# An attention and routed-FFN block on one core: front transfers, turn and tail in another order, two blocks normalised by ScalarE

## The chip, the core and the metric

The kernel runs on one core of a Trainium2 chip. The metric is the device time of one execution in microseconds (us). The engines are named as the profile names them: PE (TensorE), PEld (its weight loads), DVE (VectorE), ACT (ScalarE), POOL (GpSimd) and SP (the engine that issues most DMAs). All take their instructions in order and wait on semaphores.

## The reference

```python
h = layernorm(x) * (1 + ca) + sa                     # x: 2 x 1024 x 128
qkv = h @ c_attn_w.T + c_attn_b                      # 16 heads of 8
q_lat, k_lat, v_lat = q @ q2l_w.T + q2l_b, k @ kv2l_w.T + kv2l_b, v @ kv2l_w.T + kv2l_b   # 32 latents
q_lat, k_lat = rope(q_lat), rope(k_lat)
att = softmax(causal((q_lat @ wqk_w.T + wqk_b) @ k_lat.T * 32 ** -0.5))
x = x + ga * ((att @ v_lat) @ l2o_w.T + l2o_b, heads joined) @ cproj_w.T ...
h = layernorm(x) * (1 + cb) + sb
scores = h @ w_router; the 512 best of 1024 tokens of a batch get h + sigmoid(score) * ffn(h), the others h
x = x + gb * that                                    # ffn: gelu(h @ W1 + b1) @ W2 + b2, 512 wide
```

`ca`, `sa`, `ga`, `cb`, `sb`, `gb` come from `silu(c) @ wmod`, six rows of 128 for each of the two batches.

## The kernel before, in words

**Units.** The 16 heads of each batch are taken four at a time: NU = 8 units, units 0 to 3 for batch 0. A unit's softmax has two passes over its scores. In the first, `max_scores` (L1250, 38 items a unit, numbered m) forms queries x keys, adds the causal mask to the diagonal tile by a product of `identb` and `maskb` (L1265), and DVE reduces each item to row maxima (`row_max`, L895). After item 26 all the maxima of the second half of the queries are there: `row_minima` (L903) combines them and splits them into a high and a low part, `turn` (L1270) transposes them on PE, ACT copies them and sends them by DMA into two extra rows of the query operand (`turned`, L517). In the second pass, `scores` (L1278) uses these 98 rows, ACT takes the exponential (`exps`), POOL clears what lies above the diagonal (L762) and `values` (L1290) multiplies by the values. This pass has NC = 12 chunks: 8 for query half 1, then 4 for query half 0.

**The order of the work** is written by `plan()` (L117). While unit t is in its second pass, PE also does the first pass of unit t + 1 and the projections of unit t + 2, and POOL rotates (`rotate`, L678: two products by a table and a sum) and splits (`k_low`, L687) the latents of unit t + 2. `MAX_AT` says in which chunks a unit's first pass lies, `PREP` where the projections, `ROPE_STEP`, `KH_STEP` and `KL_STEP` after which chunk POOL rotates, ACT writes the high part of the keys (`k_high`, L495) and POOL their low part. Unit 0's first pass has no unit to lie beside: it is `PRE` (L156), `NM_PRE` items with unit 1's projections put `BEHIND` some of them, and then come the chunks. In `PRE` `turn` of unit 0 stands behind item 26, and ACT does `k_high(1, 0)` just ahead of `turned`.

**Operands through DRAM.** Queries and keys are written by engines to `parts`, sent to DRAM by `stage(u, a, half)` (two DMAs, 768 KB; a = 0 queries, a = 1 keys) and read back head by head into `stack[u % 2]` by `load_keys` and `load_first_queries` (768 KB each). The raw q and k of all heads of a 512-token block go to `q8_scratch` by `store_q8(i)` (1 MB) and come back as `s8` for one unit by `load_s8(u)` (three DMAs of 256 KB). `q8` lies in the memory of `stack[1]`, so unit 1's first queries and keys may be loaded only when all four `store_q8` have landed. All of these are issued by SP, one after the other, in the order of L396 to L424. w2g, the second FFN weight, is loaded there too, twice.

**The front.** Blocks of 512 tokens are taken in the order 1, 0, 2, 3. For each, DVE takes the statistics (`norm_stats`), ACT the square root (`deviation`), DVE normalises into `zn` (`normalise_first`, L813: four instructions of 128 columns and a reciprocal), PE transposes, ACT modulates, PE projects (`project_block`, L1142), ACT and DVE split q and k (`qk_high`, `qk_low`), and DVE adds the bias to the values (`v_copy`, L839). ACT also builds the diagonal matrices (`diagonals`) from which `rows` makes broadcast rows in PE products.

**The tail.** Of the last two blocks of tokens the second layer norm, the router, the FFN and the ranking are in the hand-written list `TAIL` (L76), which every engine walks in the same order. A name in it means that item's instructions on each engine that has any: "f1" one of the FFN's first-layer products on PE, "gelu" its activation on ACT, "router" the score product and ACT's copy, "compare" PE's small transposes and DVE's comparisons, "z" the second norm, "zT" its transpose and ACT's modulation, "res" a product into the block's own bank. ACT's functions lie in tables: square root, gelu and exponential each need a table load when the one before was another.

## Time and profile before

| | us |
|---|---|
| median of 3 runs (lowest, highest) | 455.72 (454.58, 457.77) |
| the profiled execution, its own time | 454.58 |
| its span, first to last instruction | 452.8 |

The profile is of the execution that took 454.58 us: 452.8 us of span and 1.8 us around it. Times in the rows below are us from the span's start unless they are marked ns. The page's first part gives busy time, share of the span and instruction count of each engine; its second cuts the span in 40 slices of 11.3 us, with PE's granted clock in tenths. A row of the timeline is: start, us, engine, line, operation, output and inputs, partitions x elements, count, and in brackets the idle time ahead of it with what ended it. A row of the chain of waits is: start, us, engine and line, or DMA.

### The profile page before, as it was taken

What the parts mean: (1) busy time and instruction counts of PE and PEld (TensorE: products, weight loads), DVE (VectorE), ACT (ScalarE), POOL (GpSimd) and SP (SyncE); (2) the same over time, 40 slices, a digit from 0 to 9 for tenths busy, and PEclk for the clock granted to TensorE, in tenths of its full rate; (3) what the DMA queues carried; (4) which work ended last, traced back from release to release, by engine and by line L of the source; (5) the groups of instructions that cost most, each with busy time, mean ns of one, the idle gap of its engine ahead of it and who ended that gap; (6) DMA issues with size and microseconds to landing.
All of it is one profiled execution on the core that took longest, in us unless ns stands there. A gap on an engine that the chain in (4) does not pass through costs nothing.

```text
span 452.8 us, 7182 instructions
## 1 busy us (share of the span) xinstructions
PE 401.7 (89%) x2394; PEld 232.0 (51%) x2394; DVE 303.7 (67%) x667; ACT 262.7 (58%) x394; POOL 189.2 (42%) x195
## 2 busy tenths in 40 slices
PE   3897856979999999999999999999978988999786
PEld 2454524445555554555555455555554544475456
DVE  6889893428947775875777587577757960822683
ACT  3266441735656767666666866666555757836270
POOL 3300584632647468377745637474500243012000
PEclk9999985559999999999999999999999999999999
DMA  8179799953871495379249537921860000001001
GB/s 264 67 234 324 186 297 282 275 148 108 252 202 71 140 292 129 130 218 274 80 140 286 136 120 219 274 90 69 269 153 1 0 3 4 1 1 48 0 1 47
DMA packets 26803, 66.07 MB, mean 146 GB/s; under 512 B 2256, under 2 KB 7152, under 8 KB 23568
## 3 DMA queue, kind: packets, MB, share of 16 engines
q1 hardware_dynamic: 24144, 54.41, 39.6%
q10 hardware_dynamic: 2624, 11.21, 9.5%
q8 instruction: 20, 0.33, 0.3%
q14 instruction: 15, 0.12, 0.1%
HBM read 34.94 MB, written 30.41 MB: 144 GB/s over the span
## 4 chain that ended last, share of the span: by engine, by line
PE 65%; DMA 14%; DVE 6%; ACT 6%; issue 5%; ACTq 2%; SPq 2%; DVEq 0%
PE ps L1261 17%; PE ps L1300 16%; PE ps L1286 13%; DMA operands<-parts 6%; DMA q_scratch<-stack 4%; PE ps L1379 3%; PE ps L1316 3%; PE ps L1247 3%; PE ps L1265 3%; DMA extra<-in_vmap 2%; DVE pm L899 2%; ACT probs L507 2%; PE ps L1241 2%; ACT rope L484 2%; DMA stack<-operands 1%
## 5 line engine op out<-in xcount | busy, mean ns | idle before, releaser
L899 DVE TENSOR_REDUCE pm<-ps 128x1 f32<-128x512 f32 (+3 forms) x304 | 189.8, 658 | 81.7 <-PE ps L1265 62.7
L507 ACT ACTIVATE probs<-ps 128x1024 f32<-128x1024 f32 (+1 forms) x192 | 151.1, 810 | 98.0 <-PE ps L1286 97.2
L1261 PE MATMUL ps<-stack 96*128 96x512 f32 (+3 forms) x384 | 136.7, 405 | 15.7 <-DMA stack<-operands 4.9
L1286 PE MATMUL ps<-stack 98*128 98x512 f32 (+3 forms) x384 | 115.9, 391 | 1.5 <-ACT probs L507 1.0
L1261 PEld LDWEIGHTS ps<-stack 96*128 96x128 f32 x384 | 70.9, 200 | 80.4 <-issue 69.1
L682 POOL TENSOR_TENSOR rope<-rope,tables 128x512 f32<-128x512 f32 x56 | 70.8, 1275 | 77.7 <-ACT rope L484 77.6
L762 POOL TENSOR_SCALAR_AFFINE_SELECT probs<-probs 128x512 f32<-128x512 f32 x64 | 40.8, 637 | 138.0 <-ACT probs L507 138.0
L1300 PE MATMUL ps<-probs,vu 128*32 128x512 f32 (+3 forms) x768 | 82.7, 502 | 2.5 <-ACT oc L537 2.4
L1286 PEld LDWEIGHTS ps<-stack 98*128 98x128 f32 x384 | 67.7, 199 | 16.5 <-issue 7.2
L484 ACT ACTIVATE rope<-ps,consts 128x512 f32<-128x512 f32 x56 | 37.9, 686 | 19.5 <-PE ps L1241 14.7
L1265 PE MATMUL ps<-maskb,identb 128*128 128x128 bf16 (+2 forms) x176 | 47.3, 269 | 0.0
L685 POOL TENSOR_TENSOR rope<-rope 128x512 f32<-128x512 f32 x28 | 35.7, 1274 | 2.2
L1241 PE MATMUL ps<-s,wsplit 96*128 96x512 f32 x64 | 29.5, 482 | 2.4 <-DMA s<-q_scratch 2.4
L1265 PEld LDWEIGHTS ps<-maskb,identb 128*128 128x128 bf16 x176 | 18.0, 102 | 25.7 <-issue 20.5
L1300 PEld LDWEIGHTS ps<-probs,vu 128*32 128x32 f32 x768 | 15.4, 108 | 21.0 <-issue 13.5
L1247 PE MATMUL ps<-rope,weights 128*128 128x512 f32 x30 | 19.0, 721 | 1.1 <-DVE rope L1050 0.9
L492 ACT ACTIVATE parts<-ps,bqk 128x512 fp32r<-128x512 f32 x16 | 11.0, 688 | 14.6 <-PE ps L1247 14.2
L891 DVE SCALAR_TENSOR_TENSOR parts<-ps,bqk,parts 128x512 fp32r<-128x512 f32 x16 | 12.0, 750 | 10.1 <-ACT parts L492 10.0
L690 POOL TENSOR_TENSOR parts<-rope,parts 128x512 fp32r<-128x512 f32 x14 | 17.9, 1280 | 0.0
L1241 PEld LDWEIGHTS ps<-s,wsplit 96*128 96x128 f32 x64 | 13.1, 213 | 8.1 <-issue 4.1
L1316 PE MATMUL ps<-late,weights 128*128 128x512 f32 x32 | 15.2, 608 | 1.7 <-ACT late L575 0.9
L1379 PEld LDWEIGHTS ps<-w2g,parts 128*128 128x128 f32 x128 | 14.6, 192 | 1.6 <-issue 0.8
(161 smaller groups left out, 358.0 us busy)
## 6 DMA issues: line engine op xcount, KB each, us to landing
operands<-parts SPq DMA_DIRECT2D x32, 512.0 KB, 3.0
stack<-operands SPq DMA_DIRECT2D x20, 768.0 KB, 7.2
stack<-operands ACTq DMA_DIRECT2D x12, 768.0 KB, 7.3
operands<-parts SPq DMA_DIRECT2D x32, 256.0 KB, 3.4
s<-q_scratch SPq DMA_DIRECT2D x21, 256.0 KB, 4.7
q_scratch<-stack SPq DMA_DIRECT2D x4, 1024.0 KB, 8.7
xs<-in_x SPq DMA_DIRECT2D x4, 256.0 KB, 6.9
tables<-in_tables SPq DMA_DIRECT2D x1, 1024.0 KB, 7.3
```

What stands on the lines that cost most here:

```text
L484: nc.scalar.activation(rope_tile(u, a, half, rot), ps[:, BANK["proj", n, u], :], ACT.Identity, bias=bias).then_inc(proj_ev, 1)
L507: nc.scalar.activation(probs[:, c % RING, 2 * pair:2 * pair + 2, 0:w], E[pair][:, :, 0:w], ACT.Exp).then_inc(exp_done, 1)
L682: nc.gpsimd.tensor_tensor(r, r, table[:, 512 * half:512 * half + 512], ALU.mult).then_inc(rope_step, 1)
L685: nc.gpsimd.tensor_tensor(plain, plain, rotated, ALU.add).then_inc(rope_done, 1)
L762: nc.gpsimd.affine_select(out=p, in_=p, compare_op=ALU.is_ge, fill=0.0, base=0, pattern=[[0, G], [1, 128]], channel_multiplier=-1).then_in ...
L899: nc.vector.tensor_reduce(pm[v % 2][:, i // 4, i % 4, j:j + heads, part], ps[:, BANK["max", m, v], 0:heads * w].rearrange("p (j n) -> p j ...
L1241: mm(bank_free("proj", n, u), wsplit[:, 2 * a + rot, :], s8[:, a, 512 * half:512 * half + 512], start=True, stop=True).then_inc(proj_mm, 1)
L1247: mm(bank_free("wqk", ph, u), wqk, rope_tile(u, 0, half, 0), start=True, stop=True).then_inc(wqk_mm, 1)
L1261: ins = mm(bank[:, j, :], st[0:SR, 0, i // 4, j0 + j, 128 * (i % 4):128 * (i % 4) + 128], st[0:SR, 1, part, j0 + j, 0:w], start=(j == 0), ...
L1265: ins = mm(bank[:, :, w - 128:w], identb[:], maskb[:].rearrange("p (o n) -> p o n", o=1).to_broadcast([128, heads, 128]), start=False, sto ...
L1286: ins = mm(E[pair][:, n, 0:w], st[0:SR + 2, 1, k // 4, j, 128 * (k % 4):128 * (k % 4) + 128], st[0:SR + 2, 0, q, j, off:512], start=True, ...
L1300: ins = mm(O[32 * j:32 * j + 32, off:512], vu[t % 2][:, k, j, :], probs[:, c % RING, j, 0:w], start=(k == 0), stop=(c in LAST), skip_group ...
```

## The change

1. **SP's order** of front transfers: unit 0's second query half is staged and its keys loaded ahead of `load_s8(1)`; unit 1's queries are staged and `load_s8(2)` issued ahead of the wait for all `store_q8`; the loads of w2g come behind unit 1's keys.
2. **The front on ACT.** For blocks 2 and 3 DVE computes only rstd and -mean x rstd (`moments`), ACT normalises (`normalised`, four activations) and ACT copies the values out (`values_out`); their bias is put into the bank by a product of one row of ones with the bias row. `rows(0)` moves into `PRE`, `diagonals(3)` behind `modulated(3)`.
3. **The turn** of unit 0 moves behind item 29, `NM_PRE` from 31 to 35 items, and unit 1's first pass begins in chunk 2 instead of 3. The second part of `row_minima` is a second reduction instead of a copy of the first one's result.
4. **Steps.** `k_high` of key half 1 comes after chunk 4 instead of 5, `k_low` of it in chunk 5 instead of 6, and within a chunk POOL does `k_low` ahead of `rotate`.
5. **The mask** operands `identb` and `maskb` are F32R instead of BF16.
6. **The tail** is in another order, with an early load of gelu's table.

```diff
-KH_STEP = {5: 1, 7: 0}
-KL_STEP = {6: 1, 8: 0}
+KH_STEP = {4: 1, 7: 0}
+KL_STEP = {5: 1, 8: 0}
-NM_PRE = NM_END[0] + 4
-MAX_AT = {0: (0, 2), 1: (3, NC - 1), **{...}}
+NM_PRE = NM_END[0] + 8
+MAX_AT = {0: (0, 2), 1: (2, NC - 1), **{...}}
-BEHIND = {2: [("rows", 1, 0)], 4: [("rows", 2, 0)], ... NM_END[0] - 1: [("turn", 0, 0)]}
+BEHIND = {1: [("rows", 0, 0)], 3: [("rows", 1, 0)], 5: [("rows", 2, 0)], ... NM_END[0] + 2: [("turn", 0, 0)]}
-TAIL = [..., ("zT", 2), ("router", 2), ("z", 3), ("f1", 8), ("compare", 1), ("f1", 9), ("f1", 10), ("zT", 3), ("f1", 11),
-        ("router", 3), ("compare", 2), ("gelu", 8), ("res", 2), ("f1", 12), ("gelu", 9), ("f1", 13), ("gelu", 10),
-        ("f1", 14), ("gelu", 11), ("f1", 15), ("res", 3), ("f2", 2), ("gelu", 12), ("gelu", 13), ("gelu", 14),
-        ("gelu", 15), ("weights", 1), ("rank", 1), ("fin", 2), ("f2", 3), ("fin", 3)]
+TAIL = [..., ("zT", 2), ("z", 3), ("tanh", 0), ("router", 2), ("f1", 8), ("zT", 3), ("f1", 9), ("compare", 1), ("gelu", 8),
+        ("router", 3), ("f1", 10), ("gelu", 9), ("compare", 2), ("f1", 11), ("gelu", 10), ("res", 2), ("f1", 12),
+        ("gelu", 11), ("f1", 13), ("gelu", 12), ("f1", 14), ("gelu", 13), ("f1", 15), ("gelu", 14), ("res", 3),
+        ("f2", 2), ("gelu", 15), ("weights", 1), ("rank", 1), ("fin", 2), ("f2", 3), ("fin", 3)]
-        identb = sb("identb", [128, 128], BF16)
-        maskb = sb("maskb", [128, 128], BF16)
+        identb = sb("identb", [128, 128], F32R)
+        maskb = sb("maskb", [128, 128], F32R)
             stage(0, 1, 0)
+            stage(0, 0, 0)
+            load_keys(0, 0)
             sp.wait_ge(q8_out[0], 32)
             load_s8(1)
-            load_keys(0, 0)
-            stage(0, 0, 0)
+            store_q8(2)
             load_first_queries(0, 0)
-            for i in BLOCKS[2:]:
-                store_q8(i)
+            store_q8(3)
+            for half in HALVES:
+                stage(1, 0, half)
+            load_s8(2)
+            sp.wait_ge(q8_out[1], 32)
+            for half in HALVES:
+                load_first_queries(1, half)
+            for half in HALVES:
+                stage(1, 1, half)
+            for half in HALVES:
+                load_keys(1, half)
             for b in range(B):
                 sp.dma_start(w2g[:, b], d["w2"]).then_inc(ffn_in, 16)
-            sp.wait_ge(q8_out[1], 32)
-            for u in range(1, NU):
+            for u in range(2, NU):
...
+            def normalised(i):
+                act.wait_ge(moments_done, AT[i] - 1)
+                for n in range(4 * i, 4 * i + 4):
+                    ins = nc.scalar.activation(zn[:, n, :], xs[:, n, :], ACT.Identity, bias=shift[:, n:n + 1],
+                                               scale=rstd[:, n:n + 1])
+                ins.then_inc(zn_late, 1)
...
             deviation(3)
+            normalised(2)
             qk_high(0, 0)
             qk_high(0, 1)
+            modulated(2)
             diagonals(0)
-            modulated(2)
-            diagonals(3)
             k_high(0, 0)
+            normalised(3)
             qk_high(2, 0)
             qk_high(2, 1)
-            rows_out(0)
+            values_out(2)
             q_high(0, 1)
             modulated(3)
+            diagonals(3)
             qk_high(3, 0)
             qk_high(3, 1)
+            values_out(3)
...
                     if t + 2 < NU:
+                        if c in KL_STEP:
+                            k_low(t + 2, KL_STEP[c])
                         if c in ROPE_STEP:
                             rotate(t + 2, *ROPE_STEP[c])
-                        if c in KL_STEP:
-                            k_low(t + 2, KL_STEP[c])
...
-                nc.vector.tensor_copy(nms[:, half, 0], nm[:, half]).then_inc(nm_step, 1)
+                nc.vector.tensor_reduce(nms[:, half, 0].rearrange("p j i -> p i j"), pm[v % 2][:, half], AX.X, ALU.max,
+                                        negate=True).then_inc(nm_step, 1)
...
+            moments(2)
             parts_out(1)
-            normalise_first(2)
+            moments(3)
             parts_out(0)
             rotate_first(1, 0)
             rotate_first(0, 0)
             k_low_first(0)
-            normalise_first(3)
...
+                if i >= 2:
+                    pe.wait_ge(memsets, 7)
+                    mm(bank.rearrange("p (t c) -> p t c", c=C), ones[0:1, :],
+                       bvb[0:1, :]...to_broadcast([1, 4, C]), start=True, stop=False, skip_group_check=True)
```

## Rows read from the trace of the kernel before

**Rows 1.** The page: busy time of each engine, and PE's clock.
```profile
PE 401.7 (89%) x2394; PEld 232.0 (51%) x2394; DVE 303.7 (67%) x667; ACT 262.7 (58%) x394; POOL 189.2 (42%) x195
...
PEclk9999985559999999999999999999999999999999
```

**Rows 2.** Timeline of PE, front.
```profile
49.10 0.71 PE L1241 MATMUL ps<-s,wsplit 96*128 96x512 f32 x2
...
53.86 2.01 PE L1261 MATMUL ps<-stack 96*128 96x512 f32 x5 [1.98 <-DMA stack<-operands]
...
68.00 0.39 PE L1274 MATMUL ps<-consts,nms 128*32 128x128 f32 x1 [4.71 <-DVE nms L914]
...
73.36 0.66 PE L1261 MATMUL ps<-stack 96*128 96x384 f32 x1 [1.83 <-DMA stack<-nmT]
```

**Rows 3.** Timeline of PE, the first unit.
```profile
92.88 1.11 PE L1261 MATMUL ps<-stack 96*128 96x128 f32 x4 [2.47 <-DMA stack<-operands]
...
118.50 0.66 PE L1261 MATMUL ps<-stack 96*128 96x128 f32 x4
```

**Rows 4.** The chain that ended last, at the first unit: start, us, what.
```profile
74.41 12.26 DMA operands<-parts
```

**Rows 5.** Timeline of SP, front.
```profile
42.54 2.58 SPq L363 DMA_DIRECT2D s<-q_scratch  x3
45.16 0.58 SPq L388 DMA_DIRECT2D stack<-operands  x1
...
69.38 0.69 SPq L382 DMA_DIRECT2D operands<-parts  x1
```

**Rows 6.** The page: DMA issues, KB of one, us to landing.
```profile
stack<-operands SPq DMA_DIRECT2D x20, 768.0 KB, 7.2
...
s<-q_scratch SPq DMA_DIRECT2D x21, 256.0 KB, 4.7
```

**Rows 7.** Timeline of POOL, front.
```profile
50.47 2.50 POOL L682 TENSOR_TENSOR rope<-rope,tables 128x512 f32<-128x512 f32 x2 [33.57 <-ACT rope L484]
```

**Rows 8.** Timeline of ACT, front.
```profile
66.72 0.62 ACT L499 CAST parts<-rope 128x512 fp32r<-128x512 f32 x1 [3.17 <-POOL rope L685]
...
68.71 1.26 ACTq L529 DMA_DIRECT2D stack<-nmT  x1
```

**Rows 9.** Timeline of DVE, front.
```profile
62.59 0.74 DVE L891 SCALAR_TENSOR_TENSOR parts<-ps,bqk,parts 128x512 fp32r<-128x512 f32 x1
```

**Rows 10.** The chain that ended last, in a middle unit.
```profile
178.19 0.91 PE ps L1247 x2
179.11 0.47 PE ps L1286 x2
...
179.89 0.99 PE ps L1300 x8
```

**Rows 11.** Timeline of POOL, the same unit.
```profile
196.68 1.27 POOL L685 TENSOR_TENSOR rope<-rope 128x512 f32<-128x512 f32 x1
...
198.52 1.28 POOL L690 TENSOR_TENSOR parts<-rope,parts 128x512 fp32r<-128x512 f32 x1
```

**Rows 12.** Timeline of ACT, the same unit.
```profile
199.13 1.94 ACT L507 ACTIVATE probs<-ps 128x1024 f32<-128x1024 f32 x2 [0.52 <-PE ps L1286]
```

**Rows 13.** Timeline of PE, the same unit.
```profile
205.00 1.07 PE L1300 MATMUL ps<-probs,vu 128*32 128x512 f32 x8 [0.34 <-ACT oc L537]
```

**Rows 14.** Instructions by line and shape: busy us, mean ns of one, idle before.
```profile
L1261 PEld LDWEIGHTS ps<-stack 96*128 96x128 f32 x384 | 70.9, 200 | 80.4 <-issue 69.1 <-DMA stack<-operands 6.8
...
L1265 PEld LDWEIGHTS ps<-maskb,identb 128*128 128x128 bf16 x176 | 18.0, 102 | 25.7 <-issue 20.5
```

**Rows 15.** The chain that ended last, in the tail.
```profile
430.11 0.79 ACT late L575
...
433.56 1.28 ACT L547
...
435.60 3.70 PE ps L1316 x8
```

More of the change, by code:

```diff
@@ L105 @@
 ROPE_STEP = {1: (0, 1), 2: (0, 0), 3: (1, 1), 5: (1, 0)}
-KH_STEP = {5: 1, 7: 0}
-KL_STEP = {6: 1, 8: 0}
-NM_PRE = NM_END[0] + 4
-MAX_AT = {0: (0, 2), 1: (3, NC - 1), **{v: (NC * (v - 1) + 1, NC * v - 1) for v in range(2, NU)}}
+KH_STEP = {4: 1, 7: 0}
+KL_STEP = {5: 1, 8: 0}
+NM_PRE = NM_END[0] + 8
+MAX_AT = {0: (0, 2), 1: (2, NC - 1), **{v: (NC * (v - 1) + 1, NC * v - 1) for v in range(2, NU)}}
 STEP_COST, COPY_COST, HIGH_COST, JOB_COST, LATE_COST, MAX_COST = 400, 600, 600, 650, 800, 90
@@ L167 @@
     "scores", "values")] + [("norm", 1, NU - 1)])})
-BANK["rows", 0, 0] = 4
 T_BANK, QK_BANK, V_BANK = (1, 0, 4, 5), ((0, 2), (7, 1), (0, 2), (7, 1)), (6, 4, 6, 4)
@@ L417, in _ @@
                     load_s8(u + 1)
-                if u == 1:
-                    for half in HALVES:
-                        load_first_queries(u, half)
                 for half in HALVES:
@@ L571, in late @@
                     nc.scalar.activation(warm[:], epsc[:, 0:1], ACT.Sqrt)
+                elif kind == "tanh":
+                    nc.scalar.activation(warm[:], epsc[:, 0:1], ACT.Gelu_apprx_tanh)
                 elif kind == "zT":
@@ L815, in normalise_first, with moments @@
                 normalise(i, zn).then_inc(zn_done, 1)
+            def moments(i):
+                q = slice(4 * i, 4 * i + 4)
+                dve.wait_ge(std_done, AT[i] + 1)
+                then(nc.vector.reciprocal(rstd[:, q], std[:, q]))
+                nc.vector.scalar_tensor_tensor(out=shift[:, q], in0=mv[:, q, 0], scalar=-1.0, in1=rstd[:, q],
+                                               op0=ALU.mult, op1=ALU.mult).then_inc(moments_done, 1)
             dve.wait_ge(silu_e, 1)
@@ L1062, in parts_out @@
                 qk_low(i, 1)
[L1063 removed]
+                if i < 2:
+                    v_copy(i)
             first_low(1, 0)
@@ L1127, in transposes @@
             def transposes(i):
-                pe.wait_ge(zn_done, AT[i] + 1)
+                pe.wait_ge(*((zn_done, AT[i] + 1) if i < 2 else (zn_late, AT[i] - 1)))
                 bank = bank_free("T", i, 0, bank=T_BANK[i])
@@ L1323, in late @@
                     return
-                if kind in ("gelu", "sqrt"):
+                if kind in ("gelu", "sqrt", "tanh"):
                     return
@@ L1417, in _ @@
             pe.wait_ge(memsets, 9)
-            rows(0)
             map_q(0, 1)
```

25 lines of the change are left out of this document (18 added, 7 removed).

## The prediction

> **What bounds the kernel now.** I read the page first. PE is busy for 89% of the span, and its clock is full except in the slices from 57 to 102 us, where it falls to about half [rows 1]. So there are two regimes. From about 93 us on PE is the bound, unit after unit. Before that it stands and waits, and the timeline of PE says for what: 1.98 us for unit 0's keys, 4.71 us for the turn, 1.83 us for the turned rows [rows 2], 2.47 us for unit 1's keys [rows 3]. The chain of waits, which I read next, runs through DMAs there; its longest piece is 12.26 us in which unit 1's keys are staged behind everything else in SP's queue [rows 4]. The end of the front is thus the moment when unit 1's keys have landed, 92.88 us [rows 3]. What comes after is PE work that must be done in any case, so an edit of the front is worth what it moves this moment, less the PE work that is then still left to do. The tail is a third regime, a relay between PE and ACT [rows 15].
>
> **1. The front: transfers and the turn.** In the trace of before s8 for unit 1 is issued at 42.54 and unit 0's keys at 45.16 [rows 5]. PE uses the first at 49.10 without a wait, and is released by the second at 53.86 [rows 2]. Both go through the same queue, and they came in the order of their issue. So the keys took 53.86 - 49.10 = 4.8 us of the queue, with the query stage behind them. The change puts the query stage and the keys ahead of s8. The keys then come in time and the wait of 1.98 us goes. But s8 now has 1.5 MB ahead of it that it hadn't; I take the same 4.8 us, which puts it at 53.9. PE's first projection of unit 1 still stands behind item 6, where PE arrives at about 49. It now waits there some 5 us, and all later row maxima are queued behind that wait. DVE, which is 0.7 us ahead thanks to the work given to ACT, runs dry.
>
> POOL's rotations for unit 1 start on these projections, at 50.47 before [rows 7], so at about 55. They run nearly without a break; I take 1 us off for a gap in them that closes (an estimate). `k_high(1, 0)` waits for the fourth, at 66.72 before [rows 8], so at about 70.5. ACT does it just ahead of `turned`, whose DMA was issued at 68.71 [rows 8]; it goes out at about 71.5. The scores, which this DMA released 4.65 us later at 73.36 [rows 2, 8], start at about 76.2. The turn's own wait of 4.71 us is filled by three items, but what is behind it was waiting for ACT and DMA anyway: it is worth nothing here.
>
> Now unit 1's keys. Its last query part was written at 63.33 [rows 9], and that comes 4.8 us later, less the part of PE's wait for the keys that DVE felt (an estimate of 1.1 of the 1.98 us, as it had items in store): 67.0. Before, SP issued the last query stage only at 69.38 to 70.07 [rows 5], since it stood behind the stores of the last two blocks and w2g; now the stage goes out at 67.0 to 67.9. Behind it come the same transfers as before: three of s8 for unit 2, two of queries, four of staged keys, two of keys. From 70.07 to 92.88 these took 22.8 us. So unit 1's keys land at 67.9 + 22.8 = 90.7, 2.2 us earlier. The wait for s8 of unit 2 goes too, which lies ahead of that moment and counts for nothing.
>
> What is left to do then is more. Unit 1's first pass now begins with chunk 2, and its first item stands ahead of chunk 2's scores. PE waits for the keys with chunk 2 undone: two pairs of scores 0.94, the map 0.91, the values 0.99 [rows 10] and a projection of about 0.2, 3.0 us. Front: -2.2 + 3.0 = +0.8 us. Below, everything of s8's delay is recovered and the clock is full sooner: -7. Above, the delay of 4.8 us passes through: +5.
>
> **2. Blocks 2 and 3 on ACT, and the bias product.** DVE loses about 3 us of work in the front and ACT gains as much, on a path where `q_low(0, 1)` still waits for ACT. The first row maximum starts some 0.7 us earlier, in front of the 5 us wait that swallows it. 0. The second reduction in `row_minima` is off PE's path in every unit: 0. Without that cover each could show 0.5 us.
>
> **3. The steps of the middle units.** POOL's fourth rotation of a unit ended at 196.68 + 1.27 = 197.95, and then came `k_low`, 1.28 us [rows 11]. The change puts `k_low` of half 1 ahead of that rotation. Its `k_high` is put ahead of two exponentials of chunk 5, which come about 0.5 us later, and POOL's clearing with them. So the rotation ends 1.3 to 1.8 us later. ACT's `k_high` of half 0, after chunk 7, waits for it, and the two exponentials of chunk 8 are queued behind, at 199.13 before, when they had themselves waited 0.52 for PE [rows 12]. They come at about 200.1. From there ACT runs without a gap through the turned rows and their DMA to the copy of the accumulated output, for which PE already waits 0.34 at 205.00 [rows 13]. So ACT is 1.0 us late at a place where PE has no slack. The keys' own stage doesn't come earlier, as SP issues it behind the other half's. Bounds for a unit: 0, if ACT catches up, and 1.3, the whole `k_low`. I take 0.5, nearer to 0, since POOL and ACT are idle for 58% and 42% of the span [rows 1]. Six units have it: +3.0 us (0 to 7.8).
>
> **4. The mask.** 176 masks are added. A BF16 weight load took 102 ns, one of the other type 200 ns [rows 14]. The load runs beside the product ahead of it, mostly one of 512 columns. The product itself is short, and four of 128 columns of the other type took 0.51 us up to the next row, 0.13 each [rows 3], so no penalty for few columns is to be seen. I take 0. The bounds are 176 x 0.098 = +17 us, if every load stands open, and -4 us (an estimate: 0.02 us each, a sixth of those 0.13), if like types follow each other better.
>
> The page "TensorE: Matmul & The Clock Gate" of the Trainium skill says, in "Weight-path perf modes", that the fast weight load is on for 128 weights of a type other than FP32. That rule speaks against this edit, and the trace agrees with it, 102 ns against 200. By it alone the sum would be 17 us worse; by the row's place beside a long product it isn't.
>
> **5. The tail.** The chain leaves PE twice: from 430.1 to 430.9 for ACT's modulation, 0.79, and from 432.9 to 435.6 for ACT's copy, gelu's table, 1.28, and the first gelu [rows 15]. In the second stretch PE does 1.2 us of other products. So it stands for 0.8 + 2.7 - 1.2 = 2.3 us, and some 0.2 go at its restarts. In the new order the table is loaded right after the last square root, while PE is in the router product, block 3's transpose is followed by f1 products that are ready, and the gelus start eight products earlier. I find nothing on PE that is late next. Tail: -2.5 us (-3.5 to -1).
>
> **The sum.** Against the profiled execution, 454.6 us (452.8 of span, 1.8 around it): +0.8 + 0 + 3.0 + 0 - 2.5 = +1.3, so 455.9 us. The median of the runs, 455.7, is 1.1 above this execution, so a median of the changed kernel may lie as much above.
>
> **Rivals.**
> - *The front pays in full.* s8 for unit 1 comes nearly in time, as the queue is idle for moments now. Then the chain of part 1 starts 4.8 us earlier, and unit 1's keys land at 85.9. The time is 455.9 - 4.8 = 451.1, and about 449 if PE's clock comes back sooner. For it: SP's issue alone takes 2.58 us for s8 [rows 5]. Against it: 7.2 us from issue to landing for keys [rows 6]. Chance 0.30.
> - *The delay on ACT never reaches PE.* Part 3 is 0: 452.9. For it: PE waits only 0.34 there. Chance 0.20.
> - *Slower: the rotation that comes late.* Each of six units pays the whole 1.3 us and chunk 8 to 10 drag unit t + 1's first pass with them: 455.9 + 6 x 0.8 = 460.7. It decides from where ACT's `k_high` waits over 1 us for POOL in every unit. Chance 0.12.
> - *Slower: mask loads stand open.* Half of them do: +8.6, 464.5. For it: PEld's idle time ahead of masks is nearly all "issue" [rows 14], so they are not pulled far ahead. Chance 0.06.
> - My forecast, 455.9 (451 to 460 by itself): 0.32.
>
> **How the numbers follow.** A measurement of this kernel tells about 1% from no change, 4.6 us: 450.0 and 459.1 are the bounds. Faster: two thirds of the first rival, a quarter of the second, a tenth of the forecast, 0.28. Slower: most of the two slower rivals and a little of the forecast, 0.20. Same: 0.52. The range for 8 in 10 is 447 to 462. Below it lies a front that pays with the tail's best; above it the masks.
>
> **What would show it.** Right, if PE's first L1241 of unit 1 waits 4 to 5 us for s8 near 54, scores start near 76, L1261 of unit 1 is released by DMA near 90.7, ACT's L499 waits about 1 us for POOL in units 0 to 5, a unit is some 0.5 us longer, and the gelu table is loaded near 426 with no PE wait over 0.5 us after it. Wrong, if s8 waits under 2 us, or if the units are shorter than before: then the masks gained, or the steps.

## The result and the profile after

The changed kernel takes 468.96 us (median of 12 runs, 461.44 to 475.14), beside 455.66 us of the kernel before on the same chip (12 runs, 449.46 to 466.39). The ratio is 1.027, with a 95% interval of 1.019 to 1.034. The forecast was 455.9 us, and its range ended at 462: it is slower, by more than the range allowed. The ratio and its interval are of the undisturbed executions of both kernels, and the profiled one after, of 468.38 us with a span of 466.3, is not among them: it has 20.5 us at the lower clock in unit 6, where a second profile, of 463.36 us in experiment 1, has 3.4.

The page of the changed kernel, against [rows 1]:

```profile
PE 410.6 (88%) x2398; PEld 253.1 (54%) x2398; DVE 300.0 (64%) x659; ACT 263.9 (57%) x405; POOL 189.3 (41%) x195
...
PEclk9999685599999998999999999999965999999999
```

PE is busy 9 us longer although it has only 4 instructions more, and its granted clock has a new dip in the slices from 338 to 361 us. Busy time of PE grows when the clock is at its lower level (1.2 in place of 2.4 GHz). So part of the loss is waits, and part is what the clock does after them.

The timeline of PE in the front, against [rows 2]:

```profile
54.35 1.22 PE L1285 MATMUL ps<-s,wsplit 96*128 96x512 f32 x2 [5.06 <-DMA s<-q_scratch]
...
72.77 0.39 PE L1318 MATMUL ps<-consts,nms 128*32 128x128 f32 x1 [2.83 <-DVE nms L949]
...
84.04 0.76 PE L1305 MATMUL ps<-stack 96*128 96x512 f32 x1 [7.52 <-DMA stack<-nmT]
```

The wait for s8 stands where it was forecast, at 54.35, and is 5.06 us long. The row maxima (L1305, before L1261) no longer wait for keys, as they did at 53.86 [rows 2]. But the turned rows release PE only at 84.04, 8 us later than forecast. The timelines of ACT and of SP say why, against [rows 8] and [rows 5]:

```profile
71.49 0.62 ACT L519 CAST parts<-rope 128x512 fp32r<-128x512 f32 x1 [3.20 <-POOL rope L710]
...
73.48 1.26 ACTq L549 DMA_DIRECT2D stack<-nmT  x1
```

```profile
71.42 0.99 SPq L395 DMA_DIRECT2D stack<-operands  x2
...
84.28 2.18 SPq L390 DMA_DIRECT2D stack<-operands  x2
```

Before, the 16 KB of turned rows were issued at 68.71 [rows 8], 4 us ahead of unit 1's first queries (768 KB each). Now they are issued at 73.48, 2 us behind them, and take about 10 us in place of 4.65.

In a middle unit, POOL and ACT, against [rows 11, 12]:

```profile
197.37 1.28 POOL L715 TENSOR_TENSOR parts<-rope,parts 128x512 fp32r<-128x512 f32 x1
198.60 2.52 POOL L707 TENSOR_TENSOR rope<-rope,tables 128x512 f32<-128x512 f32 x2
201.20 1.29 POOL L710 TENSOR_TENSOR rope<-rope 128x512 f32<-128x512 f32 x1
...
205.64 1.27 POOL L715 TENSOR_TENSOR parts<-rope,parts 128x512 fp32r<-128x512 f32 x1
```

```profile
202.52 0.62 ACT L519 CAST parts<-rope 128x512 fp32r<-128x512 f32 x1 [2.03 <-POOL rope L710]
203.04 1.93 ACT L527 ACTIVATE probs<-ps 128x1024 f32<-128x1024 f32 x2
```

`k_high` of half 0 waits 2.03 us for POOL's fourth rotation; the forecast had about 1. The exponentials behind it follow without a gap, where ACT had waited 0.52 us for PE before [rows 12]: ACT is late now. The chain that ended last goes on from POOL:

```profile
205.68 1.25 POOL parts L715
...
207.96 7.45 DMA stack<-operands
215.41 0.04 issue
215.45 0.55 PE ps L1305 x3
```

`k_low` of half 0 comes late, so its stage and the loading of the next unit's keys do, and PE waits for them in the next unit (1.14 us at 215.45). The units' starts are read from the timeline of PE, as the first product of scores in each. An undisturbed middle unit, one without a stretch at the lower clock, is 39.8 us before and 41.0 to 41.2 after. (The unit shown has 3.4 us at the lower clock and takes 43.2; the waits of 2.0 us are the same in the others.) The stretch from the last unit's start to the end is 82.2 us before and 79.9 after.

In this pair of profiles unit 1 starts at 128.6 us before and 127.6 after, units 1 to 6 take 242.1 and 258.9 us, and the rest 82.2 and 79.9. So the whole difference of the two spans, 13.5 us, lies in the units here, and none in the front. The profiled execution before has a late front: in the eight other profiles of kernels with the old front, below, unit 1 starts at 122.2 to 130.0 us, in the four with the new one at 127.6 to 129.8. What the front costs has to be read from ratios.

In the tail, ACT's timeline, against [rows 15]:

```profile
432.38 0.59 ACT L583 COPY extra<-ps 128x512 f32<-128x512 f32 x1 [0.93 <-PE ps L1379]
432.98 1.28 ACT L591 ACT_TABLE_LOAD   x1
```

The table of gelu is loaded beside other work, and no gelu stands behind it; the longest wait of PE behind it is 0.92 us, which the kernel before has too. And the weight loads by line and shape, against [rows 14]:

```profile
L1309 PEld LDWEIGHTS ps<-maskb,identb 128*128 128x128 f32 x176 | 37.2, 211 | 2.2 <-issue 0.5
```

A mask's load takes 211 ns in place of 102.

### The profile page after: what moved, and what is told of

It is laid out like the page before. It is cut to its first block, busy times and chain, and to the rows that moved or that the text cites. A ratio compares the mean times of both kernels' runs of the same rounds, so it can differ in the third digit from the quotient of the medians.

```text
span 466.3 us, 7200 instructions
## 1 busy us (share of the span) xinstructions
PE 410.6 (88%) x2398; PEld 253.1 (54%) x2398; DVE 300.0 (64%) x659; ACT 263.9 (57%) x405; POOL 189.3 (41%) x195
## 4 chain that ended last, share of the span: by engine, by line
PE 50%; DMA 15%; POOL 9%; DVE 8%; ACT 7%; issue 7%; SPq 1%; ACTq 1%; DVEq 0%
PE ps L1305 12%; PE ps L1330 9%; PE ps L1344 9%; DMA stack<-operands 8%; ACT probs L527 4%; DVE pm L933 3%; PE ps L1291 3%; POOL rope L707 3%; PE ps L1423 3%; POOL parts L715 3%; PE ps L1360 3%; PE ps L1285 2%; DMA extra<-in_vmap 2%; DMA stack<-nmT 2%; PE ps L1309 2%
## 5 line engine op out<-in xcount | busy, mean ns | idle before, releaser
L933 DVE TENSOR_REDUCE pm<-ps 128x1 f32<-128x512 f32 (+3 forms) x304 | 190.8, 658 | 99.1 <-PE ps L1309 77.3
L1305 PE MATMUL ps<-stack 96*128 96x512 f32 (+3 forms) x384 | 139.0, 408 | 20.7 <-DMA stack<-nmT 7.5
L1305 PEld LDWEIGHTS ps<-stack 96*128 96x128 f32 x384 | 72.9, 203 | 90.1 <-issue 73.9
L1330 PE MATMUL ps<-stack 98*128 98x512 f32 (+3 forms) x384 | 114.3, 388 | 2.3 <-ACT probs L527 1.5
L788 POOL TENSOR_SCALAR_AFFINE_SELECT probs<-probs 128x512 f32<-128x512 f32 x64 | 40.3, 634 | 147.9 <-ACT probs L527 147.9
L1344 PE MATMUL ps<-probs,vu 128*32 128x512 f32 (+3 forms) x768 | 83.9, 509 | 2.6 <-ACT oc L557 2.2
L504 ACT ACTIVATE rope<-ps,consts 128x512 f32<-128x512 f32 x56 | 38.0, 685 | 21.3 <-PE ps L1285 17.1
L1309 PE MATMUL ps<-maskb,identb 128*128 128x128 f32 (+2 forms) x176 | 47.5, 270 | 0.0
L1309 PEld LDWEIGHTS ps<-maskb,identb 128*128 128x128 f32 x176 | 37.2, 211 | 2.2 <-issue 0.5
L1291 PE MATMUL ps<-rope,weights 128*128 128x512 f32 x30 | 17.6, 673 | 1.8 <-DVE rope L1087 0.9
L519 ACT CAST parts<-rope 128x512 fp32r<-128x512 f32 x15 | 9.2, 613 | 15.7 <-POOL rope L710 15.6
```

What stands on the lines that cost most here:

```text
L504: nc.scalar.activation(rope_tile(u, a, half, rot), ps[:, BANK["proj", n, u], :], ACT.Identity, bias=bias).then_inc(proj_ev, 1)
L788: nc.gpsimd.affine_select(out=p, in_=p, compare_op=ALU.is_ge, fill=0.0, base=0, pattern=[[0, G], [1, 128]], channel_multiplier=-1).then_in ...
L933: nc.vector.tensor_reduce(pm[v % 2][:, i // 4, i % 4, j:j + heads, part], ps[:, BANK["max", m, v], 0:heads * w].rearrange("p (j n) -> p j ...
L1305: ins = mm(bank[:, j, :], st[0:SR, 0, i // 4, j0 + j, 128 * (i % 4):128 * (i % 4) + 128], st[0:SR, 1, part, j0 + j, 0:w], start=(j == 0), ...
L1309: ins = mm(bank[:, :, w - 128:w], identb[:], maskb[:].rearrange("p (o n) -> p o n", o=1).to_broadcast([128, heads, 128]), start=False, sto ...
L1330: ins = mm(E[pair][:, n, 0:w], st[0:SR + 2, 1, k // 4, j, 128 * (k % 4):128 * (k % 4) + 128], st[0:SR + 2, 0, q, j, off:512], start=True, ...
```

## The experiments

Each kernel was timed in 5 rounds beside the kernel before on the same chip. "Before with" means the kernel before plus one part, the others are the changed kernel with parts undone. Ratios have their 95% interval in brackets. Where the expectation speaks of a unit's start or a chunk's start, it is the first product of its scores in the timeline of PE.

**1. The change again.** No edit.

> The changed kernel itself, unchanged, so that the others of this call have it on the same chip. Both theories expect what was measured: about 2.5% above the kernel before, 461 to 475 us, units 1 to 5 some 41.6 us long against 39.8.

470.98 us, 1.032 [1.025, 1.038]. The loss is there again. Its profile is of an execution of 463.36 us. Unit 1 starts at 128.4, units 1 to 6 take 252.9 us, 10.8 more than before, and the end 79.9.

**2. The steps undone; the steps alone.** In the first, in the changed kernel, in the second the same lines the other way round in the kernel before:

```diff
-KH_STEP = {4: 1, 7: 0}
-KL_STEP = {5: 1, 8: 0}
+KH_STEP = {5: 1, 7: 0}
+KL_STEP = {6: 1, 8: 0}
...
-                        if c in KL_STEP:
-                            k_low(t + 2, KL_STEP[c])
                         if c in ROPE_STEP:
                             rotate(t + 2, *ROPE_STEP[c])
+                        if c in KL_STEP:
+                            k_low(t + 2, KL_STEP[c])
```

> The changed kernel with the steps of the middle units as before (KH_STEP, KL_STEP, and POOL's rotate ahead of k_low in a chunk). Theory A (the later fourth rotation on POOL delays ACT's k_high, the last k_low and with it the next keys): units 1 to 5 go back to 39.8 us or less, PE's wait for keys in them vanishes, the time falls by 9 to 12 us to about the kernel before or 1% under it. Rival B (the F32R mask is what lengthens the unit, by 22 dearer loads): the units stay at 41 us or more and the time falls by less than 3 us.

> The kernel before with only the new steps of the middle units. Theory A: units of 41.2 to 41.8 us, 8 to 12 us slower than before, ratio 1.018 to 1.026. Rival B: units of at most 40.3 us, under 3 us slower.

Undone: 1.016 [1.010, 1.023], undisturbed units of 39.6 us. The units are as theory A has them, but the time falls by some 7 us and not by 9 to 12, so there is a loss left that it didn't know of. Alone: 1.019 [1.009, 1.028], a ratio that rests on two executions, with undisturbed units of 41.1 us, and ACT waits 16.5 us for POOL's rotations, in 8 waits. The six in the units are of 2.0 to 2.1 us, where the kernel before has 0.25 to 0.53. So the steps are half of the loss or somewhat more; the rest is in the front.

**3. The mask alone.**

```diff
-        identb = sb("identb", [128, 128], BF16)
-        maskb = sb("maskb", [128, 128], BF16)
+        identb = sb("identb", [128, 128], F32R)
+        maskb = sb("maskb", [128, 128], F32R)
```

> The kernel before with only identb and maskb in F32R. Theory A: within 2 us of before (the load lies beside the product ahead of it), though the mean load doubles from 102 to about 210 ns. Rival B: 6 to 12 us slower, every unit 1 us or more longer.

0.999 [0.995, 1.004], undisturbed units of 39.6 to 39.7 us, 0.1 under the kernel before. The mask costs nothing that can be seen.

**4. The front alone; the front with SP's order of before.** The changed kernel with steps, mask and tail undone; in the second SP's order too:

```diff
             stage(0, 1, 0)
-            stage(0, 0, 0)
-            load_keys(0, 0)
             sp.wait_ge(q8_out[0], 32)
             load_s8(1)
+            load_keys(0, 0)
+            stage(0, 0, 0)
...
```

> The kernel with the front, the turn, the second reduction of the minima and ACT's normalising of the change, but with the steps, the mask and the tail of the kernel before. Theory A (the front itself costs, because unit 1's scales come 5 us later and the 16 KB rows' DMA then meets the first queries of unit 1): scores start near 84.5 us, unit 1's second pass starts near 128 us against 123 to 124 of kernels with the old front, middle units of 39.7 us, time 4 to 6 us above the kernel before (ratio 1.009 to 1.013). Theory B (the rest of the loss of the runs so far is only clock drops that the new steps and the front's neighbours bring, the front itself is neutral): unit 1 starts at the same time as with the old front, ratio 0.995 to 1.005.

> The same, with SP's whole order of the kernel before put back, so of the front only the turn's place, the row max order, the second reduction and ACT's normalising remain. Theory A (SP's order is the cost): unit 1's scales reach PE near 49 us, POOL's first rotation starts near 50, the rows' DMA takes 4.5 to 5 us again, scores start near 75 us, and the time is 0 to 2 us from the kernel before (ratio 0.996 to 1.004). Rival (ACT's normalising and the turn behind eight maxima are the cost): scores start at 80 us or later although the scales are early, and the ratio stays at 1.009 or above.

Alone 1.019 [1.013, 1.026], more than the 1.009 to 1.013 of theory A; with SP's old order 1.024 [1.018, 1.029], where theory A of that run had 0.996 to 1.004. In the second, the row's DMA and the start of the scores (73.8 us) are as theory A had them, and the time isn't. The timeline of PE shows a new wait that takes the place of the old:

```profile
90.88 1.12 PE L1297 MATMUL ps<-stack 96*128 96x128 f32 x4 [8.09 <-DMA stack<-operands]
```

In both runs unit 1's second pass starts at 129.8 us. I had taken the start of the scores for the cost, but SP issues the loads of unit 1's keys at 84.5 us in the one and at 85.4 in the other. Right at the start of unit 1 PE stands 1.73 and 1.83 us in these two, for nothing that the profile names, and the granted clock is at its lower level behind it, for 3.4 us in the one and 17.1 in the other, whose unit 1 takes 45.8 us. The steps undone and the first run of experiment 6 have this wait too, of 1.40 and 1.73 us; the kernels with the old front have at most 0.55 there.

**5. The tail alone.**

```diff
-        ("zT", 2), ("router", 2), ("z", 3), ("f1", 8), ("compare", 1), ("f1", 9), ("f1", 10), ("zT", 3), ("f1", 11),
+        ("zT", 2), ("z", 3), ("tanh", 0), ("router", 2), ("f1", 8), ("zT", 3), ("f1", 9), ("compare", 1), ("gelu", 8),
...
```

> The kernel before with the tail's new order and early table load alone. Theory: the stretch from the last unit's start to the end falls from 82.2 to about 79.9 us, ratio 0.995 (0.992 to 0.998), the front and the units as before. Rival (in the changed kernel the tail is shorter only because its work piled up ahead of it): the stretch stays within 0.5 us of 82.2 and the ratio at 1.000.

0.998 [0.994, 1.002], where 0.995 was expected: too small for this measurement to tell. In its profile the last stretch is 81.6 us, with 6.8 us of it at the lower clock; in the changed kernel it is 79.9, and in the two kernels of experiment 10 it is 79.8 and 79.9.

**6. The queries behind the row; unit 1's first maxima in chunk 3.** In the front alone, and in the front with SP's old order:

```diff
-            for half in HALVES:
-                load_first_queries(1, half)
             for half in HALVES:
                 stage(1, 1, half)
+            sp.wait_ge(row_in[HALVES[0]], 16)
+            for half in HALVES:
+                load_first_queries(1, half)
```

```diff
-MAX_AT = {0: (0, 2), 1: (2, NC - 1), ...
+MAX_AT = {0: (0, 2), 1: (3, NC - 1), ...
```

> The kernel with the front alone, with the two DMAs of unit 1's first queries moved behind the stages of its keys and behind the landing of the 16 KB row of unit 0 (one wait of SP on that row). Theory A (this row crawls only because 768 KB of queries are issued 1 to 2 us ahead of it): the row lands 4.5 to 5 us after its issue near 73, scores start at 78 to 79.5 us in place of 84.7, unit 1's second pass starts at 122 to 126 us in place of 128 to 130, ratio 1.003 to 1.012 against 1.019 for the front alone. Rival (any traffic starves the row, the stages and scales too): the row takes 8 us or more as before and scores start at 83 us or later, ratio near 1.019.

> The front with SP's order of the kernel before, and unit 1's first maxima in chunk 3 again in place of chunk 2. Theory A (with SP's old order the front was slow only because the first maximum of unit 1 stands in chunk 2, where its keys are not there yet: PE stood 8.1 us): this wait falls to 2 to 3 us, unit 1 starts at 122 to 126 us, ratio 0.998 to 1.006. Rival (the turn behind eight maxima, or ACT's normalising, costs by itself): the wait falls but unit 1 still starts at 128 us or later, ratio 1.012 or more.

The first mended the row and not the time, against theory A: 1.022 [1.016, 1.029], and unit 1 starts at 130.6. Of PE's timeline:

```profile
78.52 0.77 PE L1304 MATMUL ps<-stack 96*128 96x512 f32 x1 [2.90 <-DMA stack<-nmT]
...
91.57 1.11 PE L1304 MATMUL ps<-stack 96*128 96x128 f32 x4 [5.70 <-DMA stack<-operands]
```

The row's wait is 2.90 in place of 7.5 to 8 us, so it was the queries ahead of it that held it up. But PE then stands 5.70 us for unit 1's operands. The second run takes the front's loss away altogether: 1.000 [0.996, 1.004].

```profile
90.31 1.12 PE L1297 MATMUL ps<-stack 96*128 96x128 f32 x4 [2.95 <-DMA stack<-operands]
```

ACT's normalising, the values' bias, the turn behind eight maxima and the second reduction, which are all still in it, together cost nothing that can be seen.

**7. Chunk 2 alone in the kernel before; chunk 3 with SP's new order.**

> The kernel before with unit 1's first maxima planned from chunk 2 in place of chunk 3, and nothing else. Theory A (this is the front's cost: PE meets the operands of unit 1, which land at 90 to 92 us whatever comes earlier, one chunk sooner, stands 5 to 8 us there instead of 2 to 3, and does chunk 2 behind them): chunk 3 of unit 0 starts at 98 to 101 us in place of 91 to 95, unit 1 starts 3 to 6 us later than with chunk 3, ratio 1.007 to 1.015. Rival (the chunk is harmless in the old front, whose turn stands behind four maxima; the cost needs the new turn): ratio 0.997 to 1.004.

> The change's front with its own SP order, but unit 1's first maxima in chunk 3 again. Theory A (the chunk is all of the front's cost, SP's order costs nothing because everything waits for unit 1's operands anyway): ratio 0.998 to 1.005, unit 1 starts at 123 to 127 us although scores start at 84 us. Rival (SP's order costs by itself, since scores start 11 us later and two chunks of them stand behind the operands): unit 1 starts at 127 us or later, ratio 1.008 or above.

```profile
92.08 1.12 PE L1261 MATMUL ps<-stack 96*128 96x128 f32 x4 [7.46 <-DMA stack<-operands]
```

Chunk 2 alone costs 1.5%: 1.015 [1.009, 1.021]. Chunk 3 of unit 0 starts at 102.0 us. In the profiles of kernels with the old front it starts at 91.1 to 99.1. This profile is of the longest execution of its kernel, 469.87 us; but experiment 4's second run, which has chunk 2 too, has 100.4 in an ordinary one. So theory A holds there. In the other run the rival does: SP's order costs too when chunk 3 is given back, 1.012 [1.005, 1.018], with scores that start at 84.8 and unit 1 at 127.4. The two don't add: both together are the 1.019 of the front alone. One reading fits both, how many chunks' work of unit 0 is still undone when unit 1's operands land at 90 to 92 us. It is a reading of the timelines, no run varies this amount by itself.

**8. Which of the steps.** The kernel before with the new steps but POOL's old order; with `KH_STEP` alone; with `KL_STEP` alone.

> The kernel before with the new steps of k_high and k_low (4 and 5 in place of 5 and 6), but with POOL's rotation still ahead of k_low inside a chunk. Theory A (POOL's new order delays the last rotation by one k_low of 1.3 us, and ACT's k_high, k_low of half 0, its stage and the keys' load follow late): with the old order the loss shrinks; units of 39.6 to 40.0 us and a ratio of 1.000 to 1.005. Rival (the earlier steps themselves are the cost, whatever the order): units near 41 us and a ratio of 1.015 or more, as with both.

> The kernel before with ACT's first k_high one chunk earlier (4 in place of 5) and nothing else: k_low and POOL's order stay. Since the planner reads this step, one maximum product moves from chunk 5 to chunk 4 with it. Theory A (the run with POOL's order put back was as slow as the one with the new order, so k_high's step is the cost: 0.62 us of ACT fall ahead of the exponentials of chunk 4, the last select and POOL's fourth rotation come later, and ACT waits for it in chunk 8): middle units of 40.8 to 41.2 us, ratio 1.012 to 1.018. Rival (k_low's earlier step on POOL is the cost): units of 39.6 to 39.8 us, ratio 0.997 to 1.003.

> The kernel before with k_low of the first half in POOL's chunk 5 in place of 6, behind the rotation as before, and nothing else (the planner doesn't read this step). Theory A (k_high's earlier step costs 0.8 us per unit, as its own run showed, and k_low's 0.7 more as the difference of that run to the one with both): units of 40.2 to 40.6 us, ratio 1.004 to 1.010. Rival (k_low costs only together with the early k_high, because only then ACT waits for the fourth rotation): units of 39.7 to 39.9 us, ratio 0.997 to 1.003.

Both steps in the old order: 1.015 [1.010, 1.021], units of 41.3 us. So a loss of this size comes without POOL's new order too, the main thing that my forecast had charged. (Whether it comes the same way in the changed kernel is looked at behind experiment 9.) `k_high` alone: 1.008 [1.002, 1.013], units of 40.6 us, one of 40.2, which lies between the two theories. `k_low` alone: 1.006 [1.002, 1.010], units of 40.3 us. PE shows hardly a wait in these. In these three kernels, which have the old order, most of the cause is on DVE. First the kernel before, then the one with `k_low`'s step alone, in the same place of the unit:

```profile
197.25 0.74 DVE L912 CAST nms<-nm 128x16 fp32r<-128x16 f32 x1
198.03 0.55 DVE L914 TENSOR_TENSOR nms<-nm,nms 128x16 fp32r<-128x16 f32 x1
```

```profile
199.90 1.21 DVE L914 TENSOR_TENSOR nms<-nm,nms 128x16 fp32r<-128x16 f32 x1
```

```profile
199.79 1.28 POOL L690 TENSOR_TENSOR parts<-rope,parts 128x512 fp32r<-128x512 f32 x1
201.03 1.22 POOL L762 TENSOR_SCALAR_AFFINE_SELECT probs<-probs 128x512 f32<-128x512 f32 x2
```

A subtraction of 16 numbers a partition takes 1.21 us, from the start of POOL's `k_low` to its end. That is 0.66 more than before, and a unit is 0.5 longer. In the run of `k_high` alone the same happens to the copy in front of it, beside POOL's rotation:

```profile
151.91 1.29 DVE L912 CAST nms<-nm 128x16 fp32r<-128x16 f32 x1
```

```profile
151.89 1.28 POOL L685 TENSOR_TENSOR rope<-rope 128x512 f32<-128x512 f32 x1
```

The Trainium skill, "SBUF — State Buffer", in "SBUF: two separate sides", says that GpSimd and VectorE share one pair of ports as an exclusive lock: whichever instruction of the two takes it first has it to its end, where VectorE's is one in a two-port mode or with two inputs in SBUF. The traces agree: in the middle units of these runs such an instruction ends 0.02 to 0.04 us after the one of POOL that it runs beside, whereas the reduction beside them never waits.

**9. The two steps with the second reduction.** The kernel before with one step, and with

```diff
-                nc.vector.tensor_copy(nms[:, half, 0], nm[:, half]).then_inc(nm_step, 1)
+                nc.vector.tensor_reduce(nms[:, half, 0].rearrange("p j i -> p i j"), pm[v % 2][:, half], AX.X, ALU.max,
+                                        negate=True).then_inc(nm_step, 1)
```

> The kernel before with k_high's first step in chunk 4, and DVE's copy of the minima replaced by the change's second reduction. Theory A (the steps cost what they do because DVE's copy and subtraction of the minima stand until the POOL instruction that runs beside them has ended: in the run of k_high alone the copy took 1.29 us and the subtraction 0.55 in every unit of 40.6 us, and 0.17 and 1.14 in the one of 40.2): the reduction takes 0.19 us, the subtraction starts earlier and ends with POOL's rotation, 0.9 to 1.15 us, and all middle units are of 40.1 to 40.3 us; ratio 1.003 to 1.007. Rival (ACT's wait for the fourth rotation is the whole cost): units stay at 40.6 us, ratio 1.008.

> The kernel before with k_low's first step in POOL's chunk 5, and the second reduction. Theory A (in the run of k_low alone the subtraction took 1.21 us in place of 0.55, since it started just after POOL's k_low and ended with it; that is the 0.5 us per unit): started some 0.5 us earlier it ends with the rotation instead, 0.4 to 0.5 us, and the units are of 39.6 to 39.9 us, ratio 0.997 to 1.003. Rival (it is the selects of POOL, which stand 1.3 us later behind k_low, that PE and ACT wait for): units stay at 40.3 us and the ratio at 1.005 or above, however short DVE's instructions are.

With `k_low`: 1.002 [0.997, 1.008], and all five middle units are 39.7 or 39.8 us. Its subtraction now starts during the rotation and ends with it:

```profile
154.50 0.19 DVE L912 TENSOR_REDUCE nms<-pm 128x16 fp32r<-128x32 f32 x1
154.73 0.51 DVE L915 TENSOR_TENSOR nms<-nm,nms 128x16 fp32r<-128x16 f32 x1
```

With `k_high`: undisturbed units of 40.1 to 40.2 us, as expected, where it had 40.6:

```profile
153.80 0.19 DVE L912 TENSOR_REDUCE nms<-pm 128x16 fp32r<-128x32 f32 x1
154.02 1.10 DVE L915 TENSOR_TENSOR nms<-nm,nms 128x16 fp32r<-128x16 f32 x1
```

Its ratio, 1.011 [1.002, 1.019], is above the 1.003 to 1.007 expected and has too wide an interval to show these 2 us in all. The reduction by itself doesn't shorten a unit: with it and the old steps, as in the front alone, units are 39.8 us as before. So with the old order the cost of each step alone is DVE held up by POOL, wholly for `k_low`, by half for `k_high`. The other half, 0.4 us, lies in chunks 4 and 5 (the way from the scores of chunk 4 to those of 5 is 5.0 us in place of 4.4, the next one 3.0 in place of 3.2). There `k_high` stands ahead of exponentials, and one maximum product has moved in the plan, since the planner counts `k_high`'s cost; which of the two it is wasn't tried.

The changed kernel itself is another case, for it has the second reduction already and POOL's new order. Its DVE, beside the unit shown above:

```profile
199.75 0.19 DVE L943 TENSOR_REDUCE nm<-pm 128x16 f32<-128x32 f32 x1
199.98 0.19 DVE L946 TENSOR_REDUCE nms<-pm 128x16 fp32r<-128x32 f32 x1
200.20 0.95 DVE L949 TENSOR_TENSOR nms<-nm,nms 128x16 fp32r<-128x16 f32 x1
```

All of `row_minima` takes 1.4 us here and 1.5 in the kernel before. The undisturbed middle units of the profiles, in us (a chunk's time is the way from its first product of scores to that of the next; ACT's wait is that of `k_high` of half 0 for POOL):

| kernel | unit | `row_minima` | ACT's wait | chunks 4 and 5 | chunk 8 | chunk 9 |
|---|---|---|---|---|---|---|
| before | 39.8 | 1.5 | 0.2 to 0.3 | 7.7 | 2.7 | 2.2 |
| `k_low` alone | 40.3 | 2.2 | 0.25 | 7.7 | 3.2 | 2.2 |
| `k_high` alone | 40.6 | 2.1 | 0.8 | 8.0 | 3.2 | 2.2 |
| both, old order | 41.3 | 2.8 | 0.8 | 8.0 | 3.8 | 2.2 |
| both, new order (the steps alone) | 41.1 | 1.6 | 2.1 | 8.0 | 3.0 | 2.8 |
| changed | 41.1 | 1.4 | 2.0 | 8.0 | 2.9 | 2.8 |

With the old order chunk 8 grows as `row_minima` does. With the new order `row_minima` is as short as in the kernel before, and the growth is in chunk 9 too, where ACT comes 1.2 us later still. So by these rows it isn't DVE that costs in the changed kernel and in the steps alone. It is ACT's wait for the fourth rotation, the mechanism of the forecast, with 0.4 us of `k_high`'s step in chunks 4 and 5 beside it. Both steps in the old order with the second reduction, which would have set the two apart, weren't run.

**10. Before with the good parts; the change mended.** The first is the kernel before with tail, mask and the queries behind the row. The second is the changed kernel with steps, SP's order and chunk 3 as before.

> The kernel before with the new tail, the mask in fp32r, and the first queries of unit 1 behind the row's landing; front, turn and steps as before. Theory A (the row's starvation is also what makes the kernel before start its scores at 74 us in some executions and at 84 us in others): scores always start at 73 to 76 us, the tail stretch is 79.9 to 81.6 us, and the time is 2 to 6 us under the kernel before (ratio 0.987 to 0.996). Rival (the queries then land late and PE waits for them instead of for the row): PE waits for unit 1's operands for 5 us or more, unit 1 starts at 126 us or later, ratio 0.998 or above.

> The changed kernel with three of its edits undone: the steps, SP's order, and unit 1's first maxima in chunk 2; the turn, ACT's normalising and copies, the mask and the tail stay. Theory A: units of 39.6 us, the last unit to the end 79.9 us, scores at 73 to 74 us; 2 to 4 us under the kernel before, ratio 0.991 to 0.997. Rival (the gain of the tail is smaller than this measurement sees): ratio 0.997 to 1.003.

0.999 [0.995, 1.002] and 0.997 [0.994, 1.001]: neither is told from the kernel before, where theory A had them 2 to 6 and 2 to 4 us under it. In their profiles units are 39.6 to 39.7 us and the last stretch is 79.8 and 79.9. Of the 3 us that these two things are worth, the runs' scatter leaves nothing to see. In the first, the operands of unit 1 are waited for 3.87 us, and unit 1 starts at 124.4: the queries' new place brings nothing that can be seen.

## Why the prediction was wrong

**Part 1, the front, "+0.8".** Measured alone it is 1.9%, some 8.7 us (5.9 to 11.6). Unit 1's start, at 127.6 to 129.8 us against 125.5 on average in the nine profiles with the old front, shows some 3 of them. Up to 6 us more stand in unit 1 of single profiles, behind PE's wait at its start (experiment 4). Where the rest lies is open.
- s8 at 53.9: right (54.35). Unit 1's operands at 90.7: right, they are there when PE comes to them at about 91.
- "nmT DMA issued at 71.5, released 4.65 later": 73.48, and about 10 us. The step that failed took the duration of a transfer from a trace in which nothing large was ahead of it. By my own times it went out at the moment of the first queries, and I didn't ask what it met. Moving the queries behind it brought PE's wait from 8 to 2.90 us, and no time.
- "2.2 earlier": it wasn't a gain against other executions of the kernel before. With the mask alone, with both steps in the old order and with `k_high` alone, which all have its front, PE is released at 90.1 to 91.6; the profiled execution, with 92.88, was a late one.
- "What is left to do then, 3.0 us": the right step, and mis-sized. It is the term of part 1 that failed. Experiment 7 gives 1.5% for it alone, 6.8 us (4.2 to 9.5). PE's wait grows from 2.1 us with `k_high` alone to 7.46. That is the undone chunk, which I had priced with rows of a middle unit, where the clock is at its upper level; in that run the granted clock is at its lower one until 98 us, and the same products take twice as long.
- SP's order I had at -2.2, by keys that land earlier. They land no earlier than in the other executions of the old front, and s8's delay passes on to the row. With chunk 3 the order costs 1.2%.

**Part 2, ACT's normalising and the bias product, "0".** Right: in experiment 6 they stay, and the ratio is 1.000.

**Part 3, the steps, "+3.0 (0 to 7.8)".** Measured alone 1.9%, 8.4 us (4.2 to 12.6), and undoing them in the changed kernel gives back 1.5%, some 7 us; the undisturbed units give 6 x 1.3 = 7.8. The mechanism is the one that I named. The fourth rotation ends 2.1 us later in an undisturbed unit, where I had 1.3 to 1.8. `k_high` waits 2.0 us for it in place of about 1, and ACT, late from there on, lengthens chunks 8 and 9. The step that failed is the sentence "I take 0.5, nearer to 0, since POOL and ACT are idle for 58% and 42% of the span": idle time elsewhere in the unit takes nothing off a delay in this chain, and a unit is 1.3 us longer, my upper bound. Of this 0.4 us is in chunks 4 and 5, where I had charged nothing. The next unit's keys are issued 0.9 us later in an undisturbed unit, and PE waits for them (0.6 to 1.8 us). But chunks 0 and 1 are together only 0.1 us longer, so this wait costs little by itself. The rival of 460.7, "the rotation that comes late", had the size and the point from which it decides right, and a chance of only 0.12. What I had not seen at all is DVE. It decides in the kernels with one step or with the old order, not in the changed one, whose order and second reduction keep `row_minima` at 1.4 us. That it stays out of the chain there is luck, for I hadn't asked.

**Part 4, the mask, "0".** Right: 0.999 [0.995, 1.004]. The rival of open mask loads is out. The load is twice as long, and a unit isn't longer.

**Part 5, the tail, "-2.5".** Right in the profile, -2.3 us; its ratio alone, 0.998, doesn't tell it from nothing.

**The clock.** I had left it out of the middle units. In the profiled execution after, PE waits 1.78 us for operands at 172.85 and 1.80 us for ACT at 339.75, and each time the granted clock falls behind it, for 3.4 us from 174.0 and for 20.5 us from 341.3. The unit of the latter is 50.9 us long, where the kernel before has 43.1 and no stretch at the lower clock between 102 and 450 us. That is the worst case and no fair measure: in the profile of experiment 1, of 463.36 us, the units have two stretches of 3.4 us, and unit 6 takes 44.5. Over the executions of experiment 1 that its ratio compares the mean granted clock is 0.940, and 0.960 before. How much of the loss is the clock and how much the waits themselves can't be told apart by these runs. The parts measured alone multiply to 1.019 x 1.019 x 0.998 x 0.999 = 1.035, near the 1.027 and 1.032 of the whole. My range had its upper end at +1.4% since I let neither the front nor the steps reach their upper bounds, +5 and +7.8, at the same time; both did, and went beyond.

## What to carry to other kernels

An edit that moves a consumer ahead is not worth what the consumer gains but what is still undone when the slowest transfer lands: price the work that is put behind that transfer at the clock of that place. A delay in a chain that has no slack at its end is to be charged whole, however idle its engines are elsewhere. Before a small instruction of VectorE that stands in a chain, look at what GpSimd does in the same microsecond of the new order, and prefer a form that doesn't stand behind it. A small transfer that releases an engine is to be issued ahead of large ones on any queue; its duration in a quiet trace is a lower bound. (Here that mended the row's own delay and brought no time, since the operands were then what PE waited for.)

## What the runs showed of the hardware

- VectorE's CAST and TENSOR_TENSOR of 128x16 in SBUF take 0.17 to 0.18 us alone and up to 1.30 us beside an instruction of GpSimd, ending 0.03 us after it (experiments 8 and 9). TENSOR_REDUCE of 128x32 took 0.19 us in every place of each run, also beside GpSimd. The change's second reduction, which I had priced at nothing, is thus a gain of 0.5 us a unit beside `k_low`'s early step and 0.4 beside `k_high`'s, and of nothing beside the old steps. In the changed kernel it wasn't measured alone: the steps alone, without it, have the same units of 41.1 us.
- A DMA of 16 KB on ACT's queue took 4.65 us issued ahead of two of 768 KB on SP's, and about 10 us issued 2 us behind them. In the profiles of the tail alone and of `k_low` alone the old front itself fell into this: the row went out 0.8 and 0.6 us ahead of them (70.96, 72.09), and PE went on 12 to 13 us later. (There the profile names the first queries' DMA as what PE waited for, which lands at about the same time; that it was the row is inferred, as PE needs unit 1's queries only later.) Issued 2.5 us ahead, with the mask alone, it took 6.
- The mask's product took 269 and 270 ns on average in the two types, though its weight load took 102 and 211.
